# Late key-group transposes moved from the end of units 2 and 12 to behind the scores of units 3 and 13

## The chip, the cores and the metric

One core of one Trainium2 chip runs the kernel. The metric is the device time in microseconds (us) of one execution, the median of several runs. Engines are named as the profile names them: PE is TensorE (PEld its weight loads), DVE is VectorE, ACT is ScalarE, POOL is GpSimd, SP is SyncE, whose queue only issues DMAs here.

## The reference

The layer takes x of 4 x 1024 x 256 and a context of 4 x 64 x 192. It adds to x a cross attention of its normalised rows to the context (16 heads of 16), and then a feed-forward of the normalised result: a shared SwiGLU of 512 hidden columns plus the two best of eight SwiGLU experts per row, weighted by their probabilities.

```python
q = (layernorm(x) @ Wq + bq)      # 4 x 16 heads x 1024 x 16
k, v = ctx @ Wk + bk, ctx @ Wv + bv
attn = softmax(clip(q k^T / 4, -1e4, 1e4))
x = x + (attn v) @ Wo + bo
h = layernorm(x)
w, idx = top2(softmax(h @ gate_w^T)); w = w / sum(w)
x = x + swiglu(h, shared) + sum_i w_i * swiglu(h, expert[idx_i])
```

## The kernel before, in words

The 4096 rows are 32 tiles of 128. Every float32 product is made from float16 halves, a high part and the low part that is left, in three products (high x high, high x low, low x high). The making of a low part is a subtraction of two operands; most of them run on POOL.

The work has four stages. First, in eight groups of four tiles, x is normalised and projected to queries; the highest score of each row and head is found from the high halves (`row_scores` on PE, `row_max` on DVE), clipped (`clip_max` on DVE, L1114; `clip_late` on POOL, L711, for groups 6 and 7 alone), transposed on PE with four transposes (`max_t`, L1601) and copied by DVE to where PE reads it (`copy_max`, L1120). Second, attention runs in 16 units of two tiles. Third comes the shared feed-forward in 32 steps, with the routing beside it, and fourth the experts, whose rows are gathered and scattered by indirect DMAs.

There is no planner: each engine has its own program, written out in order, and engines wait for each other by semaphores. An engine waits in order, so whatever stands behind a wait waits with it. Each engine's attention stage is a function `unit(u)`, called for u = 0, 1, 2, ...:

- PE: `scores(u)` (24 small matmuls, after the exponentials of unit u-1 have read the score banks); then, four times, `weigh(u-2, r)` (probabilities times values, after the low part of those probabilities, L740, is made) and `subtract_max(u, r)` (after the clip of quarter r); then the `max_t` calls of the units that have one; last `project(u-4)` (the output projection, after the residual of unit u-5 was added, L1180).
- DVE: four clips of the scores (L1140); in units 0, 1, 3 and 13 a `copy_max`; the residual addition and moments of unit u-5; the normalisation of unit u-2 (L1152, L1160); in units 2 and up the late row maxima (L1105); in units 3 and 5 `split_lo` (L1200), the low half of a shared weight of 128 x 1024. In unit 15 it scales the second normalisation ahead of its clips.
- ACT: four exponentials (L912), casts to the high part (L919), the cast of the attention output (L964), in units 1 to 3 the high half of a weight (L905).
- POOL: in units 0 to 2 the masked keys (L661), in unit 3 `low_weight(1)` (L718), in units 2 and 12 first of all `clip_late`; then the four low parts of the probabilities (L740), and before the last of them the low part of the output of unit u-2 (L733).
- SP: the DMA transposes of the attention outputs, in order of units.

There are six buffers for exponentials and three for the halves of the probabilities, so PE, DVE and ACT can be a unit or so ahead of POOL and no more.

Group 6 holds the tiles of units 12 and 13, group 7 those of 14 and 15; `subtract_max(u)` waits for the copied maxima of its group. `max_t` of both writes bank 7, which the late scores of units 4 to 11 use too, after the copy of group 6.

Of the kernel before, what the change touches and what calls it, by code (L numbers as in the profile page):

```python
# [17 lines left out]
def build(nc, x, ctx_t, wq, bq, wk, bk, wv, bv, wo, bo, gate_t, w_all, out):  # L18
# [14 lines left out]
    NG = NT // GT  # L33
# [35 lines left out]
    with ExitStack() as ctx:  # L69
# [301 lines left out]
        def max_bank(n):  # L371

            return 6 if n < NG - 2 else 7

        def score_bank(j):

            if j >= LATE_MAX:
                return 7
            if j < WIDE_TO and j % 4 >= 2:
                return j % 2  # L380
            return 4 + j % 2

        def scores_read_for(j):

            if j >= LATE_MAX:
                return j
            return max(j - 3, 0) if j < WIDE_TO else j - 1
# [8 lines left out]
        def late_scores(u):  # L396

            if u < 2:
                return range(LATE_MAX - 8 + 4 * u, LATE_MAX - 4 + 4 * u)
            if 4 <= u < 12:  # L400
                return range(LATE_MAX + u - 4, LATE_MAX + u - 3)
            return range(0)
# [70 lines left out]
        def known(u, lag):  # L473

            return 0 <= u - lag < NU
# [1076 lines left out]
        def _(pe):  # L1552
            def mm(o, a, b, first, last, check=False):
                return pe.matmul(o, a, b, start=first, stop=last, skip_group_check=not check)  # L1554
# [19 lines left out]
            def row_scores(js):  # L1574

                for j in js:
                    t, hf = divmod(j, HF)
                    n, i = divmod(t, GT)
                    if i == 0 and hf == 0:
                        pe.wait_ge(kblk_ready, HF * (n * B // NG + 1))  # L1580
                    pe.wait_ge(qh_ready, HF * n + hf + 1)
                    if t > 0:
                        pe.wait_ge(smax_used, scores_read_for(j))
                    if j == LATE_MAX:
                        pe.wait_ge(mt_copied, NG - 1)
                    mm(bank[score_bank(j)][:, :], qx[:, 0, hf, bass.ts(t, P)],
                       k_blk[:, 0, n * B // NG, hf].rearrange("p h k -> p (h k)"),
                       True, True).then_inc(smax_ready, 1)

            def max_t(n):  # L1590
                if n < NG - 2:
                    pe.wait_ge(mcl_ready, n + 1)
                else:
                    pe.wait_ge(mcl_late, n - NG + 3)
                if n == NG - 2:
                    pe.wait_ge(scale_ready, 1)
                elif 1 <= n < NG - 2:
                    pe.wait_ge(mt_copied, n)
                for i in range(GT):
                    c = 64 * i  # L1600
                    ins = pe.transpose(bank[max_bank(n)][:, c:c + 64].bitcast(F16),  # L1601
                                       m_cl[:, n % 2, i].rearrange("p r h -> p (r h)"), ident[:, :])
                ins.then_inc(mt_ready, 1)
# [55 lines left out]
            def scores(u):  # L1659

                pe.wait_ge(ql_ready, HF * (u * UC // GC + 1))
                pe.wait_ge(klo_ready, HF * (u // UB + 1))
                if u == 0:
                    pe.wait_ge(smax_used, WIDE_TO)
                if u > 0:
                    pe.wait_ge(exp_ready, RT * u)
                for hf in range(HF):
                    for i, (a, c) in enumerate(THREE):
                        for r in range(RT):
                            rows = slice(r * RP, (r + 1) * RP)  # L1670
                            ins = mm(bank[r][:, bass.ts(hf, UC)],
                                     k_blk[rows, a, u // UB, hf, 2 * r:2 * r + 2, :].rearrange("p h k -> p (h k)"),
                                     qx[rows, c, hf, bass.ts(u, UC)], hf == 0 and i == 0, False)
                            if hf == HF - 1 and i == 2:
                                ins.then_inc(st_scored, 1)

            def subtract_max(u, r):
                pe.wait_ge(mt_copied, u * UC // GC + 1)
                pe.wait_ge(st_clipped, RT * u + r + 1)
                if u == 0 and r == 0:  # L1680
                    pe.wait_ge(neg_ready, RT + 1)
                for hf in range(HF):
                    ins = mm(bank[r][:, bass.ts(hf, UC)], neg_ind[:, r, hf].rearrange("p a k -> p (a k)"),
                             m_t[:, bass.ts(u, UC)], False, True)
                ins.then_inc(st_ready, 1)

            def weigh(u, r):

                if r == 0 and u == 0:
                    pe.wait_ge(smax_used, LATE_MAX)  # L1690
                    pe.wait_ge(vblk_ready, 2)
                    pe.wait_ge(vblk_hi, 2)
                if r == 0 and u > 0:
                    pe.wait_ge(of_ready, u)
                par, b = u % PB, u // UB
                pe.wait_ge(pl_ready, RT * u + r + 1)
                for hf in range(HF):
                    j = RT * hf + r
                    for t in range(UT):
                        c = slice(hf * UC + t * P, hf * UC + t * P + P)  # L1700
                        o = bank[4 + t][:, j * OW:j * OW + OW]
                        mm(o, p_h[:, par, r, c], v_blk_h[:, b, j, :], j == 0, False)
                        mm(o, p_l[:, par, r, c], v_blk_h[:, b, j, :], False, False)
                        ins = mm(o[:, 0:2 * D], p_h[:, par, r, c], v_blk_l[:, b, j, :], False, True)
                if r == RT - 1:
                    ins.then_inc(pv_ready, 1)

            def transpose_x2(g):

                pe.wait_ge(x2l_ready, g + 1)  # L1710
                if g == 0:
                    pe.wait_ge(exp_ready, RT * NU)
                for i in range(GT):
                    for sp_ in range(2):
                        for hf in range(HF):
                            c = (i % 2) * 256 + (sp_ * HF + hf) * 64
                            ins = pe.transpose(bank[g + (i // 2 if g == 0 else i // 2 * 2)][:, c:c + 64].bitcast(F16),
                                               x2_hl[g][:, i, sp_, bass.ts(hf, P)], ident[:, :])
                ins.then_inc(x2p_ready, 1)

            def project(u):

                pe.wait_ge(ot_got[u % 2], 16 * UT * (u // 2 + 1))
                if u == 0:
                    pe.wait_ge(bo_split, UT)
                    pe.wait_ge(wo_lo, 1)
                    pe.wait_ge(mt_copied, NG - 2)
                if u >= 1:
                    pe.wait_ge(y_added, u)
                mm(bank[6][:, :], ones_h[:, :], bo_hl.rearrange("p t c -> p (t c)"), True, False)  # L1730
                for t in range(UT):
                    for i, (a, c) in enumerate(THREE):
                        for hf in range(HF):
                            ins = mm(bank[6][:, bass.ts(t, C)], o_t[:, u % 2, t, c, hf],
                                     wo_hl[:, a, hf], False, i == 2 and hf == HF - 1)
                ins.then_inc(y_ready, 1)
# [25 lines left out]
            def unit(u):  # L1762
                if known(u, 0):
                    scores(u)
                row_scores(late_scores(u)[:2])
                for r in range(RT):
                    if known(u, 2):
                        weigh(u - 2, r)
                    if known(u, 0):
                        subtract_max(u, r)  # L1770
                if u < 2:
                    row_scores(late_scores(u)[2:])
                if u == 0:
                    max_t(NG - 3)
                if u == 2:
                    max_t(NG - 2)
                if u == 12:
                    max_t(NG - 1)
                if u == NU + 1:
                    transpose_x2(0)  # L1780
                if known(u, 4):
                    project(u - 4)

            run_units(unit, 2)

            def count():
# [201 lines left out]
```

## Time and profile before

| what | value |
|---|---|
| median of 3 runs | 668.1 us (667.45 to 671.68) |
| the profiled execution: its own time | 669.82 us |
| its span | 668.1 us |
| PE busy | 579.2 us, 87% of the span |
| POOL busy | 392.9 us, 59% |
| DVE busy | 425.0 us, 64% |
| ACT busy | 344.2 us, 52% |
| mean granted TensorE clock | 0.957 of full speed |

The busy shares are means over four stages with different limits. Attention lies between about 78 and 205 us of the span; there PE is the least loaded of the four engines in many slices, and it is that stretch that has to be read by itself. All starts below are in us from the span's start, durations in us, unless a column says ns.

### The profile page before, as it was taken

The numbers are of one execution on the slowest core, as the hardware profiler recorded it, in microseconds if no ns is written. First come the engines' busy times: TensorE is split into PE (matmuls) and PEld (weight loads), VectorE is DVE, ScalarE is ACT, GpSimd is POOL, SyncE is SP. The second block draws the span as 40 slices with busy tenths as digits, with TensorE's granted clock in tenths as the row PEclk, the third lists the DMA queues.
The fourth block names the chain that finished last, engine by engine and source line by source line (L and its number), as shares of the span: only waits on it lengthen the run. The fifth ranks groups of instructions, "written<-read, shape, count | busy, mean of one in ns | idle before, by whom it ended". The sixth has DMA issues, their size and how long they took to land.

```text
span 668.1 us, 15449 instructions
## 1 busy us (share of the span) xinstructions
PE 579.2 (87%) x5212; PEld 407.9 (61%) x5212; DVE 425.0 (64%) x928; ACT 344.2 (52%) x572; POOL 392.9 (59%) x333
## 2 busy tenths in 40 slices
PE   3598774897789989998979999999999999999980
PEld 1243333676565555554546778788888787888760
DVE  5998969999786662999963444544554544444440
ACT  3988585789688853644454333333333333333430
POOL 5599796999861133421372546666657665747643
PEclk9999987999879998998999999999999999999996
DMA  8453501143126799783564646666655657755533
GB/s 261 99 79 78 143 1 34 32 114 82 32 50 198 194 204 278 220 140 97 154 127 81 108 79 99 96 109 98 102 86 106 97 102 91 107 91 86 103 43 38
DMA packets 121102, 72.44 MB, mean 108 GB/s; under 512 B 91779, under 2 KB 114246, under 8 KB 121030
## 3 DMA queue, kind: packets, MB, share of 16 engines
q1 hardware_dynamic: 101974, 44.01, 28.5%
q0 software_dynamic: 19056, 27.43, 24.9%
q8 instruction: 49, 0.80, 0.5%
q14 instruction: 23, 0.19, 0.1%
HBM read 29.47 MB, written 22.15 MB: 77 GB/s over the span
## 4 chain that ended last, share of the span: by engine, by line
PE 43%; DVE 18%; POOL 12%; issue 11%; DMA 9%; ACT 4%; SPq 2%; POOLq 0%; ACTq 0%; DVEq 0%
PE bank L1554 42%; DMA out<-w_stage,map_i 7%; POOL arena L740 6%; POOL arena L733 2%; DVE bank L1452 2%; DVE arena L1068 2%; POOL out L764 1%; DVE hidden L1444 1%; DVE arena L1105 1%; SPq L553 1%; DVE bank L1140 1%; DMA qx<-arena 1%; PE bank L1921 1%; POOL qx L751 1%; POOL arena L647 1%
## 5 line engine op out<-in xcount | busy, mean ns | idle before, releaser
L1554 PE MATMUL bank<-qx,arena 128*128 128x256 f16 (+1 forms) x1584 | 154.4, 278 | 3.1 <-DVE arena L1105 1.1
L764 POOL DMA_INDIRECT out<-w_stage,map_i x71 | 113.6, 1600 | 73.4 <-DMA out<-w_stage,map_i 43.1
L1554 PE MATMUL bank<-arena 128*128 128x34 f16 (+5 forms) x1282 | 116.1, 233 | 38.9 <-DVE bank L1140 16.7
L1554 PEld LDWEIGHTS bank<-qx,arena 128*128 (+1 forms) x1584 | 125.1, 98 | 22.0 <-issue 7.6
L1523 DVE TENSOR_TENSOR hidden<-bank,hidden 128x512 f32<-128x512 f32 x71 | 49.1, 691 | 107.9 <-ACT hidden L1037 107.9
L1554 PEld LDWEIGHTS bank<-arena 128*128 128x128 f16 (+1 forms) x1282 | 73.3, 102 | 72.3 <-issue 35.9
L1037 ACT ACTIVATE hidden<-bank 128x512 f32<-128x512 f32 x71 | 42.4, 597 | 125.2 <-PE bank L1554 125.2
L751 POOL DMA_INDIRECT qx<-rows_d,map_i x71 | 74.4, 1047 | 54.2 <-DVE lane_w L1515 29.2
L1554 PE MATMUL bank<-arena,w_stage 128*128 x852 | 104.8, 273 | 1.3 <-ACT w_stage L1043 1.2
L1554 PE MATMUL bank<-qx,w_sh 128*128 128x512 f16 x384 | 92.5, 390 | 3.4 <-ACT qx L925 1.7
L1554 PEld LDWEIGHTS bank<-arena,w_stage 128*128 128x128 f16 x852 | 81.8, 98 | 18.4 <-issue 4.5
L1554 PE MATMUL bank<-arena,qx 128*128 (+1 forms) x316 | 83.0, 387 | 4.4 <-DVE arena L1105 3.6
L740 POOL TENSOR_TENSOR arena<-hidden,arena 128x512 f16<-128x512 f32 x64 | 73.6, 1174 | 15.4 <-ACT arena L919 15.0
L718 POOL TENSOR_TENSOR arena<-w_stage,arena 128x1024 f16<-128x1024 f32 x12 | 26.1, 2173 | 91.4 <-ACT arena L905 91.4
L1542 DVE TENSOR_TENSOR w_stage<-hidden,w_stage 128x512 f16<-128x512 f32 x71 | 49.4, 696 | 44.4 <-ACT w_stage L1049 44.4
L1554 PEld LDWEIGHTS bank<-qx,w_sh 128*128 128x128 f16 x384 | 37.8, 100 | 46.5 <-DVE hidden L1444 5.1
L1049 ACT CAST w_stage<-hidden 128x512 f16<-128x512 f32 x71 | 43.9, 619 | 38.6 <-DVE hidden L1523 36.3
L1554 PEld LDWEIGHTS bank<-arena,qx 128*128 128x128 f16 x316 | 30.9, 98 | 43.2 <-issue 14.4
L912 ACT ACTIVATE hidden<-bank,arena 128x512 f32<-128x512 f32 x64 | 40.4, 688 | 29.6 <-PE bank L1554 25.7
L1554 PE MATMUL bank<-w_sh,hidden 128*128 128x256 f16 x384 | 48.5, 278 | 5.0 <-ACT x_sb L1019 4.8
L1140 DVE TENSOR_SCALAR bank<-bank 128x512 f32<-128x512 f32 x64 | 39.9, 690 | 11.4 <-PE bank L1554 11.4
L1554 PEld LDWEIGHTS bank<-w_sh,hidden 128*128 128x128 f16 x384 | 37.1, 99 | 14.9 <-issue 5.2
(194 smaller groups left out, 710.6 us busy)
## 6 DMA issues: line engine op xcount, KB each, us to landing
w_stage<-in_w_all SPq DMA_DIRECT2D x27, 512.0 KB, 4.1
out<-x_sb POOLq DMA_DIRECT2D x16, 512.0 KB, 6.8
x_sb<-in_x SPq DMA_DIRECT2D x8, 512.0 KB, 7.5
rows_d<-arena SPq DMA_DIRECT2D x8, 512.0 KB, 4.0
qx<-rows_d,map_i POOLq DMA_INDIRECT x71, 3.2
qx<-qx SPq DMA_TRANSPOSE x71, 3.7
out<-w_stage,map_i POOLq DMA_INDIRECT x71, 4.0
arena<-arena SPq DMA_TRANSPOSE x56, 2.5
```

The costliest lines, as they stand in the source:

```text
L718: pool.tensor_tensor(w[:, 1], w_stage[:, q % 4, :], w[:, 0], ALU.subtract).then_inc(w_lo[q % 4], 1)
L733: pool.tensor_tensor(o_hl[:, v % 2, :, 1], o_f[:, v % 2], o_hl[:, v % 2, :, 0], ALU.subtract).then_inc(ol_ready, 1)
L740: pool.tensor_tensor(p_l[:, u % PB, r], p_f[:, k % FB], p_h[:, u % PB, r], ALU.subtract).then_inc(pl_ready, 1)
L751: pool.indirect_dma_start(out=gathered(r), out_offset=None, in_=rows_d, in_offset=bass.IndirectOffsetOnAxis(ap=map_i[:, 0, i:i + 1], axis= ...
L764: pool.indirect_dma_start(out=out, out_offset=bass.IndirectOffsetOnAxis(ap=map_i[:, 1, i:i + 1], axis=0), in_=y_sb[:, r], in_offset=None, ...
L912: act.activation(p_f[:, k % FB], bank[r][:, :], ACT.Exp, scale=exp_scale).then_inc(exp_ready, 1)
L1037: act.activation(act_g[:, k % 2], bank[k % 2][:, :], ACT.Silu).then_inc(sp_silu, 1)
L1049: act.copy(h_sp[:, k % 3, 0], h_f[:, k % 2]).then_inc(sp_hh, 1)
L1140: dve.tensor_scalar(bank[r][:, :], bank[r][:, :], CLIP, -CLIP, ALU.min, ALU.max).then_inc(st_clipped, 1)
L1523: dve.tensor_tensor(h_f[:, k % 2], bank[2 + k % 2][:, :], act_g[:, k % 2], ALU.mult).then_inc(sp_h, 1)
L1542: dve.tensor_tensor(h_sp[:, k % 3, 1], h_f[:, k % 2], h_sp[:, k % 3, 0], ALU.subtract).then_inc(sp_hl, 1)
L1554: return pe.matmul(o, a, b, start=first, stop=last, skip_group_check=not check)
```

## The change

In PE's program alone, `max_t` of group 6 (`NG - 2`) is called in unit 3 behind `scores(3)` instead of in unit 2 behind the last `subtract_max`, and `max_t` of group 7 (`NG - 1`) in unit 13 behind `scores(13)` instead of in unit 12 behind the last `subtract_max` and ahead of `project(8)`. With each go the wait for POOL's late clip, the four transposes and the signal for DVE's copy. Nothing else is changed.

```diff
             def unit(u):
                 if known(u, 0):
                     scores(u)
+                if u == 3:
+                    max_t(NG - 2)
+                if u == 13:
+                    max_t(NG - 1)
                 row_scores(late_scores(u)[:2])
                 for r in range(RT):
                     if known(u, 2):
...
                 if u == 0:
                     max_t(NG - 3)
-                if u == 2:
-                    max_t(NG - 2)
-                if u == 12:
-                    max_t(NG - 1)
                 if u == NU + 1:
                     transpose_x2(0)
```

## Rows read from the trace of the kernel before

**Rows 1.** List of waits, 75 to 205 us: who <- whom: us, times, longest

```profile
PE bank L1601 <- POOL arena L711: 6.1, 2, 3.8
```

**Rows 2.** PE's timeline at unit 2: start, us, instructions, [idle before <- releaser]

```profile
98.32 0.40 PE L1601 MATMUL bank<-ident,arena 128*128 128x128 f16 x4 [3.75 <-POOL arena L711]
```

**Rows 3.** Chain of waits, 90 to 130 us: start, us, what

```profile
97.21 1.05 POOL arena L711
...
110.37 1.11 POOL arena L740
111.48 5.94 issue
```

**Rows 4.** POOL's timeline, units 3 to 5

```profile
103.81 2.12 POOL L718 TENSOR_TENSOR w_sh<-w_stage,w_sh 128x1024 f16<-128x1024 f32 x1
105.89 3.37 POOL L740 TENSOR_TENSOR arena<-hidden,arena 128x512 f16<-128x512 f32 x3
109.22 1.15 POOL L733 TENSOR_TENSOR arena<-arena 128x512 f16<-128x512 f32 x1
110.33 1.15 POOL L740 TENSOR_TENSOR arena<-hidden,arena 128x512 f16<-128x512 f32 x1
117.46 3.39 POOL L740 TENSOR_TENSOR arena<-hidden,arena 128x512 f16<-128x512 f32 x3 [5.97 <-ACT arena L919]
...
128.49 1.16 POOL L740 TENSOR_TENSOR arena<-hidden,arena 128x512 f16<-128x512 f32 x1
```

**Rows 5.** DVE's timeline, units 3 to 5

```profile
104.10 8.47 DVE L1200 TENSOR_TENSOR w_sh<-w_stage,w_sh 128x1024 f16<-128x1024 f32 x1
112.49 2.48 DVE L1140 TENSOR_SCALAR bank<-bank 128x512 f32<-128x512 f32 x4
...
124.18 2.22 DVE L1200 TENSOR_TENSOR w_sh<-w_stage,w_sh 128x1024 f16<-128x1024 f32 x1
```

**Rows 6.** Line 1200 alone, its later uses: ns min/median/max, first and last start

```profile
L1200 DVE TENSOR_TENSOR arena<-w_stage,arena x12: 1217/1224/3875, 237.3 to 345.7; 128x1024 f16<-128x1024 f32 x12
```

**Rows 7.** Chain of waits, 160 to 200 us

```profile
164.78 1.04 POOL arena L711
...
166.26 3.43 PE bank L1554 x32
```

**Rows 8.** PE's timeline, units 11 to 13

```profile
158.06 0.38 PE L1554 MATMUL bank<-arena,ones_h 128*128 128x512 f16 x1 [0.21 <-DVE x_sb L1180]
...
159.68 0.83 PE L1554 MATMUL bank<-qx,arena 32*128 32x256 f16 x24
...
161.39 2.17 PE L1554 MATMUL bank<-arena 128*128 128x256 f16 x44 [0.48 <-DVE bank L1140]
165.87 0.40 PE L1601 MATMUL bank<-ident,arena 128*128 128x128 f16 x4 [2.31 <-POOL arena L711]
...
168.19 1.47 PE L1554 MATMUL bank<-qx,arena 32*128 32x256 f16 x24
```

**Rows 9.** DVE's timeline, units 11 to 13

```profile
157.24 0.68 DVE L1180 TENSOR_TENSOR x_sb<-x_sb,bank 128x512 f32<-128x512 f32 x1
...
160.54 2.49 DVE L1140 TENSOR_SCALAR bank<-bank 128x512 f32<-128x512 f32 x4
162.94 0.68 DVE L1180 TENSOR_TENSOR x_sb<-x_sb,bank 128x512 f32<-128x512 f32 x1
...
169.69 2.49 DVE L1140 TENSOR_SCALAR bank<-bank 128x512 f32<-128x512 f32 x4 [3.95 <-PE bank L1554]
```

**Rows 10.** Windows: length, five engines' busy us (instructions), granted clock, DMA share, GB/s

```profile
163.00:164.00 1.00, 0.56 (x13) 0.28 (x9) 0.96 (x3) 1.00 (x3) 1.00 (x2) 1.00 0.00 0
...
168.00:169.00 1.00, 1.00 (x18) 0.61 (x20) 0.00 (x0) 0.00 (x0) 1.00 (x2) 0.50 0.00 0
```

**Rows 11.** POOL's timeline, units 13 and 15

```profile
174.01 3.39 POOL L740 TENSOR_TENSOR arena<-hidden,arena 128x512 f16<-128x512 f32 x3 [2.63 <-ACT arena L919]
...
188.67 3.39 POOL L740 TENSOR_TENSOR arena<-hidden,arena 128x512 f16<-128x512 f32 x3 [3.02 <-ACT arena L919]
```

## The prediction

> **What bounds the kernel now.** I read the list of waits first, for the attention units alone: TensorE's four small transposes (line 1601) wait twice for GpSimd's late clip (line 711), 6.1 us in all [rows 1]. That is the only thing that the change can give back, so each of the two places has to be read by itself, and the question at both is whether anybody else waits for TensorE there.
>
> The first place is the end of unit 2. TensorE's timeline shows 3.75 us of idle time before the transposes at 98.32 [rows 2]. But the chain of waits does not go through TensorE here: it runs along GpSimd, from the clip at 97.21 to the end of its last subtraction of unit 3 at 110.37 + 1.11 = 111.48 [rows 3]. GpSimd is behind and works without a break. Then come 5.94 us that the chain can't name. VectorE's timeline names them: split_lo(0), a subtraction of 128x1024, stands there from 104.10 for 8.47 us, to 112.57, and only then does the clip of unit 4 start (112.49) [rows 5]. Undisturbed, twelve others of its shape have a median of 1.224 us [rows 6]. It ends 1.09 us after GpSimd fell idle, so in effect it ran only when GpSimd had nothing left: it let GpSimd's rows from 105.89 to 111.48 pass [rows 4]. GpSimd's next subtraction needs the exponentials of unit 4, thus that late clip, and so GpSimd stands idle 5.97 us before 117.46 [rows 4].
>
> The second place is the end of unit 12. There the chain does leave GpSimd through the transposes: clip from 164.78, then TensorE for 3.43 us, transposes aside [rows 7], then VectorE's clips of unit 13 at 169.69 [rows 9]. TensorE's idle time before its transposes is 2.31 us [rows 8]. Here it is on the path.
>
> **The change, part by part.** It takes four transposes, one wait and one signal out of the end of units 2 and 12 and puts the same behind the scores of units 3 and 13. No instruction, DMA or byte is added; GpSimd's, ScalarE's and SP's orders are untouched, and VectorE's copy of the result already stands in units 3 and 13, behind four clips, 2.49 us [rows 9].
>
> *Units 2 and 3.* What the moved wait lets go is scores(3). The transposes hold them until after 98.32; at most they gain TensorE's whole idle time, 3.75 us [rows 2], less what ScalarE's exponentials of unit 2 still need. Queued behind the wait in its new place are the weighing of unit 1 and the subtraction of unit 3's maxima; they still wait for the end of the clip, 98.26 [rows 3], so TensorE keeps part of the stall. Whatever VectorE and ScalarE gain, it ends at split_lo(0): VectorE reaches it earlier and waits there until GpSimd's fixed load runs out at 111.48. Nothing in that load waits for unit 3's earlier scores, as GpSimd has no gap [rows 3, 4]. Gain taken: 0. Bounds: 0 if split_lo waits as before, 4.9 us if it gets its turn early (first rival).
>
> How this stands to a rule: in the rows split_lo(0), asked for during GpSimd's subtraction of 103.81 to 105.93, was passed over by five GpSimd instructions; split_lo(2), at 124.18, took 2.22 us and so waited for about one [rows 4, 5]. The Trainium skill, page "SBUF — State Buffer", section "SBUF: two separate sides", says that a VectorE instruction with two SBUF inputs and a GpSimd instruction share a pair of ports that whichever starts first holds for its whole instruction, while the other is blocked until that ends. By that, split_lo(0) would have run at 105.93, and would in the changed kernel run after the first GpSimd instruction that it meets: the first rival, 659.8. The case of 2.22 us agrees with the page, the one of 8.47 us does not, and here the measurement decides.
>
> *Units 12 and 13.* Without the wait, TensorE goes from the last subtraction of unit 12 (row at 161.39) to project(8). The additions of the residual, which release project, stand at 157.24 and 162.94, so a unit without such a wait takes 5.70 us [rows 9]. In unit 11 project stood at 158.06 [rows 8] and so comes at 158.06 + 5.70 = 163.76 (its residual is done at 162.94 + 0.68 = 163.62). Scores follow project by 159.68 - 158.06 = 1.62, at 165.38, and the clips follow scores by 160.54 - 159.68 = 0.86, at 166.24. Before, they start at 169.69: 3.45 us later [rows 8, 9]. Of this 2.34 is the wait. The other 1.11 is TensorE's clock: after the idle time the granted clock fell to 0.50 (1.2 GHz) in the microsecond from 168, where it was 1.00 (2.4 GHz) from 163 [rows 10], and scores took 1.47 instead of 0.83 us [rows 8]. In a normal unit, with idle times of about half a microsecond before the subtractions [rows 8], it does not fall; I take all 3.45, lower bound 2.34 if the clock falls anyway.
>
> In its new place the wait costs nothing: scores(13) would end at about 166.2, the late clip at 164.78 + 1.04 = 165.82 [rows 7]. The transposes take 0.40 us, and behind them stands the 0.48 us that TensorE waits for the first clip of a unit [rows 8]; were that cover gone, they would cost 0.40.
>
> Does it reach the end? GpSimd is busy up to 171.38 and then idle 2.63 us before unit 13 and 3.02 us before unit 15 [rows 11]. The first gap takes at most 2.63 of the 3.45; the rest stays a lead of VectorE and TensorE, and the second gap, made by VectorE's scale of the second normalisation, takes it. After that the shared and expert stages hang on the end of attention, so they move as a whole.
>
> Sum: 0 + 3.45 + 0 = 3.45 us. The profiled span is 668.10 and becomes 664.65; that execution's own time, 669.82, becomes 666.4. The median of the three runs shown is 668.1, 1.7 below that own time. 668.1 - 3.45 = **664.7 us**, a gain of 0.5%. Bounds of this case: 663.7 (the runs scatter 0.65 below their median, and a little may get through at unit 3) to 666.4 (only the 2.34, and 0.65 more).
>
> **Rivals.** *One: split_lo(0) gets an early turn.* Asked for up to 3.75 us earlier, it meets another moment of GpSimd's queue. If it runs between two GpSimd instructions, GpSimd gives up 1.09 us but its 5.97 us of idle time close: 4.88 more, 668.1 - 3.45 - 4.88 = 659.8. For it: split_lo(2) was served after one instruction [rows 5]. Against: five refusals in a row in exactly this stretch, with the same GpSimd instructions behind. Chance 0.18. By the Trainium skill's page above it would be the sure case.
>
> *Two: the gain is taken back later.* The shared stage loads weights and stores x by DMA, and if a transfer, not attention, set its pace, the lead would end there: 668.1, or 667 if part survives. Against: these transfers are issued behind signals of the same stages, and nearly all start after attention. Chance 0.12.
>
> *Three, slower than before: split_lo(2) loses its turn.* It was served at the first boundary, at about 125.3 [rows 5]. Unit 4 starts from the same state, but hundredths of a microsecond may decide this. If it waits until GpSimd runs out in unit 5, that is 128.49 + 1.16 less the 0.98 that GpSimd then doesn't wait, 128.67 [rows 4], plus 1.09: 129.76 instead of 126.40, 3.36 late, and after so long an idle time TensorE's clock falls, another 1.11 as in unit 13. 668.1 - 3.45 + 4.47 = 669.1. It decides as soon as more than one GpSimd instruction passes. Chance 0.06.
>
> **Numbers.** My own case has 0.60, the rivals 0.18, 0.12 and 0.06, 0.04 is for what I did not think of. About 1% (6.7 us) is what a measurement of this kernel can tell from no change. Only rival one goes beyond it, below 661.4: faster 0.17, within 1% 0.80, slower 0.03. The range goes from 659.6, which takes in rival one, to 667.8, which takes in part of rival two and leaves out its rest, rival three and slips, under 0.2. Most of the chance lies on one side; the likeliest case alone has 663.7 to 666.4.
>
> **What would show it.** Right: no idle time of TensorE ahead of project(8), scores of unit 13 in 0.83 us, GpSimd's gap before unit 13 near zero and the one before unit 15 still there but shorter; scores(3) two to three us earlier, split_lo(0) longer than 8.47 us by its earlier start and still ending near 112.57, unit 4's clips at the same 112.5. Wrong: a split_lo(0) of 2 to 3 us, unit 4's clips near 107 (rival one); the end of attention 3.4 us earlier but the end of the kernel not (rival two); split_lo(2) beyond 4 us (rival three); a clock of 0.50 in unit 13 in spite of the closed gap (then 2.3 instead of 3.45).

## The result, and the profile after

The changed kernel takes 660.17 us (median of 12 runs, 654.84 to 670.15) against 667.89 us before (12 runs, 660.89 to 671.68); the ratio is 0.9873, 95% interval [0.9831, 0.9915]. It is faster by 7.7 us; I had forecast 3.45 us and "within 1%". The profiled execution has a span of 655.0 us (656.74 its own time), 13.1 less than before. Ratios compare only the runs of each kernel within 1.5% of its fastest; beside after_third, before_again, before_giveway and after_giveway (below) two runs of the kernel before, at 657 us, put most of its others out of that, so these four are read by its median there, 667.98 us.

Two places had to be read. First unit 3, PE's, DVE's and POOL's timelines of the changed kernel (start, us, instructions, idle before and its releaser; these are the columns of all timelines below; a row of split_lo starts when VectorE asks, so its duration holds the wait for its turn):

```profile
97.92 0.84 PE L1554 MATMUL bank<-qx,arena 32*128 32x256 f16 x24 [0.87 <-ACT hidden L912]
99.10 0.40 PE L1601 MATMUL bank<-ident,arena 128*128 128x128 f16 x4 [0.34 <-POOL arena L711]
99.33 2.46 PE L1554 MATMUL bank<-arena 128*128 128x34 f16 x56
```

```profile
102.60 2.00 DVE L1200 TENSOR_TENSOR w_sh<-w_stage,w_sh 128x1024 f16<-128x1024 f32 x1
104.62 2.49 DVE L1140 TENSOR_SCALAR bank<-bank 128x512 f32<-128x512 f32 x4
```

```profile
102.37 1.15 POOL L733 TENSOR_TENSOR arena<-arena 128x512 f16<-128x512 f32 x1
103.48 2.13 POOL L740 TENSOR_TENSOR arena<-hidden,arena 128x512 f16<-128x512 f32 x1
```

split_lo(0) takes 2.00 us, not 8.47 [rows 5]: it asks at 102.60, is served when POOL's instruction ends at 103.52, and the POOL instruction at 103.48 is stretched to 2.13 us, 0.98 more than its kind takes. The clips of unit 4 start at 104.62 instead of 112.49, and POOL's gap of 5.97 us before unit 4 [rows 4] is gone. The second split, at 117.42, is served in the same way and takes 1.40 us.

Then units 12 and 13, PE's timeline of the changed kernel, which answers to [rows 8]:

```profile
154.65 0.83 PE L1554 MATMUL bank<-qx,arena 32*128 32x256 f16 x24
...
160.35 0.83 PE L1554 MATMUL bank<-qx,arena 32*128 32x256 f16 x24
161.12 0.40 PE L1601 MATMUL bank<-ident,arena 128*128 128x128 f16 x4
```

Scores of unit 13 follow those of unit 12 by 5.70 us (before: 168.19 - 159.68 = 8.51), at full clock, with the transposes right behind them and no idle time.

To set kernels side by side without the later stages, I measure **attention** in each profile from the first clip of unit 0 (L1140) to DVE's first product of the shared stage (L1452): before 206.32 - 78.28 = 128.0 us, after 197.69 - 79.18 = 118.5. So 9.5 us of the 13.1 are made there; the other 3.6 lie behind it, where the programs are the same. From the first to the last such product the shared stage took 146.9 us before and 144.1 after, but in a second profile of each (before_again and after_third, below) it took 142.5 and 147.8. This spread of some 5 us between executions of one program is not the change's.

### The profile page after: what moved, and what is told of

Same layout as the page of the kernel before. It is cut to its first block, busy times and chain, and to the rows that moved or that the text cites. A ratio compares the mean times of both kernels' runs of the same rounds, so it can differ in the third digit from the quotient of the medians.

```text
span 655.0 us, 15449 instructions
## 1 busy us (share of the span) xinstructions
PE 576.5 (88%) x5212; PEld 407.5 (62%) x5212; DVE 419.7 (64%) x928; ACT 344.2 (53%) x572; POOL 393.5 (60%) x333
## 4 chain that ended last, share of the span: by engine, by line
PE 56%; DVE 19%; POOL 7%; ACT 6%; issue 6%; DMA 3%; SPq 2%; POOLq 0%; ACTq 0%; DVEq 0%
PE bank L1554 54%; DVE bank L1140 3%; POOL arena L740 2%; DVE bank L1452 2%; DVE hidden L1444 2%; POOL arena L647 2%; PE bank L1921 1%; ACT arena L835 1%; DMA arena<-arena 1%; POOL arena L661 1%; POOL qx L654 1%; DMA qx<-arena 1%; DVE arena L1416 1%; DVE arena L1105 1%; DVE arena L1200 1%
## 5 line engine op out<-in xcount | busy, mean ns | idle before, releaser
L1554 PEld LDWEIGHTS bank<-qx,arena 128*128 (+1 forms) x1584 | 125.1, 98 | 24.3 <-issue 10.1
L1554 PE MATMUL bank<-qx,w_sh 128*128 128x512 f16 x384 | 90.8, 385 | 3.2 <-DVE hidden L1444 1.6
L1140 DVE TENSOR_SCALAR bank<-bank 128x512 f32<-128x512 f32 x64 | 40.0, 692 | 8.6 <-PE bank L1554 8.5
```

The costliest lines, as they stand in the source:

```text
L1140: dve.tensor_scalar(bank[r][:, :], bank[r][:, :], CLIP, -CLIP, ALU.min, ALU.max).then_inc(st_clipped, 1)
```

## The experiments

The forecast had unit 13 right and unit 3 wrong, so the runs are about split_lo(0). All edits are to the kernel before unless it says "changed", and are shown in short. In their profiles line numbers may be shifted by a few.

**One half of the change at a time.**

```diff
 # only6: group 6's transposes in unit 3; only7: group 7's in unit 13
+                if u == 3:  max_t(NG - 2)      # only6
-                if u == 2:  max_t(NG - 2)      # only6
+                if u == 13: max_t(NG - 1)      # only7
-                if u == 12: max_t(NG - 1)      # only7
```

> Only group 6's transposes are moved (unit 2 to unit 3); group 7's stay at the end of unit 12. Theory A (the gain beyond the forecast came from VectorE's split_lo(0), which in the changed kernel is asked for at another moment of GpSimd's queue and gets its turn at the next instruction boundary): split_lo(0) takes 1.3 to 2.3 us instead of 8.47, unit 4's clips start near 105 instead of 112.5, TensorE's idle time before the transposes of unit 12 is still 2 to 2.4 us; time 4.9 us below the kernel before, about 0.993 of it. Theory C (the extra gain is made in or behind unit 13): no gain that can be seen, split_lo(0) about 8.5 us or without meaning for the time.

> Only group 7's transposes are moved (unit 12 to unit 13); group 6's stay at the end of unit 2. Theory A: split_lo(0) is asked for at the same moment as in the kernel before and takes about 8.5 us again; scores of unit 13 follow those of unit 12 by 5.7 instead of 8.5 us; time 3.45 us below the kernel before, about 0.995 of it. Theory C: nearly the whole gain of the change, about 0.987. Theory B (chance decides at each boundary who gets the turn): split_lo(0) anything between 1.3 and 8.5 us here, whatever was moved.

only6: 667.36 us, 0.9952 [0.9921, 0.9983]; only7: 667.74 us, 1.0003 [0.9972, 1.0035]. PE's timelines of units 12 and 13, only6 and then only7:

```profile
161.90 0.83 PE L1554 MATMUL bank<-qx,arena 32*128 32x256 f16 x24
...
168.08 0.40 PE L1601 MATMUL bank<-ident,arena 128*128 128x128 f16 x4 [2.30 <-POOL arena L711]
...
169.93 0.83 PE L1554 MATMUL bank<-qx,arena 32*128 32x256 f16 x24
```

```profile
162.40 0.83 PE L1554 MATMUL bank<-qx,arena 32*128 32x256 f16 x24
...
168.11 0.83 PE L1554 MATMUL bank<-qx,arena 32*128 32x256 f16 x24
168.87 0.40 PE L1601 MATMUL bank<-ident,arena 128*128 128x128 f16 x4
```

Moving group 7 closes the gap of unit 13: 5.71 us between the scores instead of 8.03. That is 2.3, not 3.45, since the scores behind the wait took 0.83 here and 1.47 in the first profile: the clock's share of the term comes in some executions only. The median doesn't show the gain; attention, from one profile each, does (126.7 in only7 against 128.2 in before_again). And in only6, whose program is the changed kernel's up to unit 12, split_lo(0) was passed over by seven POOL instructions:

```profile
102.69 10.00 DVE L1200 TENSOR_TENSOR w_sh<-w_stage,w_sh 128x1024 f16<-128x1024 f32 x1
```

Theory A, as I had it, fell: the order of the program alone does not fix the turn.

**The changed kernel and the kernel before once more.** No edits.

> The changed kernel once more, since moving group 6 alone left split_lo(0) at 10 us although its program is the same up to unit 12. Theory A (the order of the program decides who gets the turn): split_lo(0) takes about 2 us again, time near 660, 0.988 of the kernel before. Theory B (chance or small shifts between executions decide): split_lo(0) is either 2 us or 8 to 10 us here, and the times of the runs lie in two groups some 5 us apart or smear over both; with 10 us the time is 3.45 below the kernel before, about 664.5, 0.995.

> The changed kernel a third time. Theory B: split_lo(0) is either near 2 us with a time near 660 or 8 to 10 us with a time near 664.5, and the median lies between the two that were measured, 0.987 and 0.997 of the kernel before. If it lies outside, something else differs.

> The kernel before once more, as a kernel of its own beside itself. Ratio 1.000 within 0.3%; split_lo(0) 8.4 us in most executions; runs below 663, if any, are ones where it got its turn.

after_again: 666.27 us, 0.9967 [0.9934, 1.0001]; after_third: 665.33, 0.9956 [0.9888, 1.0023]; before_again: 668.20, 1.0084 [1.0040, 1.0127]. split_lo(0) was passed over in both changed kernels (9.90 and 9.93 us). The runs of after_third lie in two groups, five from 656.4 to 660.0 and seven from 664.5 to 670.9. The kernel before may have a second outcome too, though a rare one: of its 70 runs beside the three sets of the changed kernel, two lie at 657.2 and 657.6, 10 us below their median and as low as the kernel that needs no turn (zero_before, below); none of them was profiled, so this is not shown. What tells the executions apart is seen in PE's timeline of after_again,

```profile
97.57 0.84 PE L1554 MATMUL bank<-qx,arena 32*128 32x256 f16 x24 [1.01 <-ACT hidden L912]
100.29 0.61 PE L1601 MATMUL bank<-ident,arena 128*128 128x128 f16 x4 [1.88 <-POOL arena L711]
100.69 3.06 PE L1554 MATMUL bank<-arena 128*128 128x34 f16 x56
```

in its DVE timeline,

```profile
104.64 9.90 DVE L1200 TENSOR_TENSOR w_sh<-w_stage,w_sh 128x1024 f16<-128x1024 f32 x1
```

and in windows of one microsecond (length, busy us of PE, PEld, DVE, ACT and POOL with instructions, granted clock, DMA share, GB/s), after_again:

```profile
101.00:102.00 1.00, 1.00 (x24) 0.82 (x21) 0.36 (x1) 0.30 (x1) 1.00 (x2) 0.50 0.07 16
```

and the first profile of the changed kernel:

```profile
100.00:101.00 1.00, 1.00 (x29) 0.96 (x25) 1.00 (x3) 1.00 (x2) 1.00 (x2) 1.00 0.00 0
```

In after_again the scores of unit 3 come early, PE then stands 1.88 us in the moved wait, the granted clock is at 0.50 (1.2 GHz) behind it, and weighing and subtracting, queued there, take 3.06 instead of 2.46 us. DVE's normalisation waits for them, so split_lo(0) is asked for later in POOL's row: 4.41 us behind the end of the late clip instead of 3.56 in the first profile. There the scores of unit 2 had been slow, those of unit 3 came later, and PE waited 0.34 us at full clock (1.00, 2.4 GHz). Counted from the first clip of unit 0, the scores of unit 3 start at 20.37 us before, 18.74 in the first profile of the changed kernel and 17.33 in after_again, and split_lo(0) is asked for at 25.82, 23.42 and 24.40: in this pair of profiles the larger head start is the one that is lost again.

**No turn needed.** The two splits write zeros.

```diff
-                    split_lo(0)   # unit 3;  split_lo(2), unit 5, alike
+                    zero_lo(0)    # the same wait and signal, memset(w[:, 1], 0.0) for the subtraction
```

> The kernel before, with the two split_lo of the attention units (0 and 2) replaced by writing zeros into the low halves of these two weights, so that VectorE reads nothing for them and needs no turn; the low parts of shared weights 0 and 2 are left out of the result. Theory A and B alike (the 5.97 us of GpSimd's idle time in unit 4 are made by the wait for the turn): unit 4's clips start near 105, GpSimd's gap before unit 4 shrinks below 1.5 us, time 5 to 7 us below the kernel before, 0.990 to 0.993. If the gap has another cause, it stays near 6 us and the time within 1 us.

> The changed kernel with the same two split_lo replaced by writing zeros (the low parts of shared weights 0 and 2 are left out). With no turn to be won or lost, the change is worth what unit 13 gives, plus the head start of unit 3 as far as nothing swallows it: theory A and B: 3.45 us below the same edit of the kernel before, at most 5, thus 0.983 to 0.988 of the kernel before. If the change's gain had nothing to do with the turn, it is about 7.7 below the same edit of the kernel before.

658.65 us, 0.9851 [0.9819, 0.9883], and 655.34, 0.9808 [0.9772, 0.9843]. Without the wait for the turn the kernel before takes 9 us less, more than the 5 to 7 that I had expected, and POOL has no gap before unit 4. Writing zeros spares more than the lost turn, though: VectorE's row is 0.48 us instead of 1.22, and no POOL instruction is stretched. The medians differ by 3.3 us, but in attention the two profiles are alike (117.8 and 118.0): in zero_after PE meets another wait in unit 10, 1.44 us for the DMA of the transposed output before 145.31, which may be why. So this pair does not settle what the moved transposes gain once no turn is lost; the next pair gives 2.9 us in attention and 2.5 in the median.

**Giving way on purpose.**

```diff
                 if u == 3:
+                    pool.wait_ge(w_lo[0], 1)
                     low_weight(1)
```

> The kernel before, with one wait more: GpSimd's low_weight(1) in unit 3 first waits for split_lo(0), so that VectorE gets its turn in every execution. Theory B (whether split_lo(0) gets its turn between GpSimd's instructions differs from execution to execution, and a lost turn costs about 4.9 us): split_lo(0) ends within 1.2 us of the end of GpSimd's last subtraction of unit 2 or of its own start, GpSimd's gap before unit 4 falls from 6 to below 2 us, time about 4.9 us below the kernel before, 0.990 to 0.994. If the lost turn was not what cost, the time stays within 1.5 us.

> The changed kernel with the same wait. Theory B: the change is worth the 3.45 us of unit 13 on top of the 4.9: about 659.5, 0.986 to 0.990 of the kernel before, 3 to 4 us below the kernel before with the same wait, and its runs scatter less than those of the changed kernel. Rival (the change's larger gain in its first measurement is its own): 7 to 8 us below the kernel before with the same wait.

before_giveway 662.36 us and after_giveway 659.88, 5.6 and 8.1 below the kernel before (667.98); the ratios are 0.9998 [0.9947, 1.0049] and 0.9959 [0.9907, 1.0011]. They lie 2.5 us apart (expected 3 to 4), and each scatters over 8 to 9 us instead of the 14.6 of after_third. In the kernel before, POOL stands 2.21 us for it,

```profile
109.33 2.13 POOL L718 TENSOR_TENSOR w_sh<-w_stage,w_sh 128x1024 f16<-128x1024 f32 x1 [2.21 <-DVE w_sh L1201]
```

and has no other gap before 149 us; attention takes 121.3 us instead of 128.0. In the changed one POOL does not need to wait, as split_lo(0), asked for at 102.88, was served before; attention takes 118.4.

**Which moment is served?** Four edits of the kernel before shift the request or what POOL does meanwhile.

```diff
 # low1_halves: low_weight(1) as two instructions
-                pool.tensor_tensor(w[:, 1], ...)
+                pool.tensor_tensor(w[:, 1, 0:512], ...); pool.tensor_tensor(w[:, 1, 512:1024], ...)
 # ask_late: six small statistics ahead of the split
+                    for i in range(6): dve.bn_stats(spare[:, i], x_sb[:, NT - 1, :])
                     split_lo(0)
 # ask_early: behind copy_max instead of behind normalise, unit 3
+                if u == 3: split_lo(0)
                 if known(u, 5): rows_of(u - 5)
 # before_gap: a break for POOL behind the late clip of unit 2
                         clip_late(NG - 2 if u == 2 else NG - 1)
+                        if u == 2: pool.wait_ge(w_hi, 2)
```

> The kernel before, with GpSimd's low_weight(1) of unit 3 made as two subtractions of 512 columns instead of one of 1024, so that VectorE asks for split_lo(0) during an instruction of the usual length. Theory A1 (VectorE loses its turn because it asks during that long instruction): split_lo(0) is served at the next boundary, 2 us or less; unit 4's clips near 106, time about 4.9 us less. Theory A2 (what counts are the GpSimd instructions that follow, not the one during which it asks): split_lo(0) stays at about 8.5 us and the time as before.

> The kernel before, with six small statistics of one tile (about 0.4 us each, one SBUF input, result unused) on VectorE ahead of split_lo(0), so that it is asked for some 2.5 us later, near 106.6, during one of GpSimd's subtractions for the probabilities, behind low_weight(1). Theory A1: it is served at the next boundary, 2.2 us or less, unit 4's clips near 108, time 3 to 4.9 us below the kernel before. Theory A2: passed over again until GpSimd runs out near 111.5, so it takes about 6 us, and the time stays. Theory B: either.

> The kernel before, with split_lo(0) asked for right behind the copy of group 6's maxima instead of behind the normalisation, at about 102.8 instead of 104.1, nothing of TensorE moved. Theory A (the moment decides, ahead of GpSimd's low_weight(1) it is served): split_lo(0) about 2 us, unit 4's clips near 106, time 4 to 5 us below the kernel before. Theory B: 2 us or 8 to 10 us.

> The kernel before, with a short break forced on GpSimd in unit 2: behind the late clip it waits for ScalarE's high half of weight 1 (ready near 99.0, GpSimd gets there near 98.2, so some 0.8 us of idle time). split_lo(0) is asked for at about 104.1 as before, during low_weight(1). Theory F (VectorE gets its turn as long as GpSimd has worked for less than about 18 us since it last stood idle or gave way, 17 instructions; later it is passed over until GpSimd runs out): asked for 5 us behind the break, split_lo(0) is served at the end of low_weight(1), 2 to 3 us, unit 4's clips near 107; time 4.9 - 0.8 = 4.1 us below the kernel before, 0.992 to 0.996. Theory E (the place in GpSimd's row decides): passed over as before, 8.4 us, time 0 to 1 us above the kernel before.

low1_halves 667.42 us, 0.9986 [0.9950, 1.0022]; ask_late 666.88, 0.9984 [0.9956, 1.0012]; ask_early 663.85, 0.9916 [0.9883, 0.9948]; before_gap 666.02, 0.9947 [0.9909, 0.9985]. In the profiles of the first three the split was passed over, whatever POOL instruction it met: 7.95, 6.40 and 7.27 us, by six, four and four instructions, each time until POOL stood idle. So neither the long instruction nor the one that follows it is the reason. ask_early's split:

```profile
104.62 7.27 DVE L1200 TENSOR_TENSOR w_sh<-w_stage,w_sh 128x1024 f16<-128x1024 f32 x1
```

ask_early gained all the same: five of its twelve runs are below 661.6, and in the profile POOL's gaps before unit 4 are 2.88 and 2.02 instead of 5.97. before_gap asks in the same place as ask_early, during POOL's last subtraction of unit 2, and is served; POOL's break:

```profile
98.90 3.38 POOL L742 TENSOR_TENSOR arena<-hidden,arena 128x512 f16<-128x512 f32 x3 [0.80 <-ACT w_sh L907]
```

and its split:

```profile
103.99 1.60 DVE L1202 TENSOR_TENSOR w_sh<-w_stage,w_sh 128x1024 f16<-128x1024 f32 x1
```

What differs is the time since POOL's last break, 5.1 against 18.8 us. The median of before_gap is only 1.3 us lower where 4.1 were expected; what its slower runs lose I can't say.

**Asking earlier, which is also the way to a better version.**

```diff
 # before_u2, after_u2 (of the changed kernel): split_lo(0) at the end of DVE's unit 2
-                if u == 3: split_lo(0)
+                if u == 2: split_lo(0)
 # after_ask_early: the changed kernel with the edit of ask_early
 # after_both_early: the same, and split_lo(2) a unit earlier
-                if u == 5: split_lo(2)
+                if u == 4: split_lo(2)
```

> The kernel before, with split_lo(0) moved on VectorE from the end of unit 3 to the end of unit 2, where VectorE stands idle for 4.5 us until TensorE's scores of unit 3. Theory E (what decides is where in GpSimd's row of instructions the turn is asked for: ahead of the last subtraction of unit 2 it is served at the next boundary, from then on it is passed over until GpSimd runs out): split_lo(0) 2.2 us or less, unit 4's clips near 106, time 4.9 us below the kernel before, 0.991 to 0.994, nothing lost elsewhere. Theory B (chance at each boundary): passed over here too in part of the executions, up to 16 us, time within 2 us of the kernel before or above it.

> The changed kernel with split_lo(0) at the end of VectorE's unit 2. Theory E: always served, whatever clock TensorE has in unit 3; time 3.45 below the same edit of the kernel before, 659 to 660, 0.987 to 0.989 of the kernel before, runs within 655 to 664 and none in a second group near 668. Theory B: two groups as in the changed kernel.

> The changed kernel with split_lo(0) asked for behind the copy of group 6's maxima in unit 3, about 2 to 4 us earlier than in the changed kernel, still behind the scores of unit 3. Theory E: it is now ahead of GpSimd's last subtraction of unit 2 in the slow-clock executions too, so 2.2 us or less; time 659 to 660.5. Theory B: two groups.

> The changed kernel with split_lo(0) asked for behind the copy of group 6's maxima, once more, since its first median rests on six runs. Theory F: split_lo(0) and split_lo(2) below 2.3 us, time 658 to 661, 0.984 to 0.989 of the kernel before. split_lo(2) is asked for about 16 us behind the last break, close to the limit, so a few runs may lose that turn and be 4 to 5 us slower.

> The changed kernel with split_lo(0) behind the copy of the maxima in unit 3 and split_lo(2) at the end of VectorE's unit 4 instead of 5, both where VectorE stands idle and within 16 us of GpSimd's last break. Theory F: both served in every execution, 1.2 to 2.3 us each; time 657 to 660, 0.983 to 0.988 of the kernel before, no second group. Theory B: two groups.

before_u2 667.25 us, 1.0003 [0.9972, 1.0034]; after_u2 664.53, 0.9944 [0.9918, 0.9971]; after_ask_early 659.96, 0.9851 [0.9791, 0.9911], and again 659.78, 0.9878 [0.9829, 0.9926]; after_both_early **658.20, 0.9846 [0.9811, 0.9881]**, the lowest median of a version that computes everything, 9.1 us below the kernel before; with 7 runs it is not clear of after_ask_early, nor of after_giveway at 659.88. before_u2 is the clearest miss, and after_u2 (659 to 660 expected) missed in the same way. DVE's timeline:

```profile
95.62 1.92 DVE L1200 TENSOR_TENSOR w_sh<-w_stage,w_sh 128x1024 f16<-128x1024 f32 x1
...
118.59 6.37 DVE L1200 TENSOR_TENSOR w_sh<-w_stage,w_sh 128x1024 f16<-128x1024 f32 x1
```

and POOL's:

```profile
129.90 3.38 POOL L740 TENSOR_TENSOR arena<-hidden,arena 128x512 f16<-128x512 f32 x3 [6.03 <-ACT arena L919]
```

split_lo(0) is served, POOL therefore has no gap in unit 4 and works on, and now split_lo(2) is passed over and the same gap of 6 us opens before unit 6. A lost turn had been followed by a break, and the break had served the next request. The second run of after_ask_early shows the same (split_lo(2) 8.08 us). In after_both_early both are early and both are served (1.29 and 1.32 us). Its profiled execution was all the same its slowest, 665.59 us: attention took 117.2 us there, but the shared stage 147.9.

The profiles in one table. "Since break" is from the start of POOL's first instruction behind its last idle time of over 0.2 us, or from the end of the last split that it gave way to, up to the request.

| kernel | split_lo(0), us | since break | split_lo(2), us | since break | attention, us |
|---|---|---|---|---|---|
| before / again | 8.47 / 7.81 | 19.9 / 20.6 | 2.22 / 1.98 | 6.7 / 1.4 | 128.0 / 128.2 |
| only6 | 10.00 | 18.4 | 1.98 | 1.4 | 128.2 |
| only7 | 8.40 | 20.0 | 1.98 | 1.4 | 126.7 |
| low1_halves | 7.95 | 20.7 | 1.98 | 1.4 | 127.9 |
| ask_late | 6.40 | 22.0 | 1.98 | 1.4 | 128.4 |
| ask_early | 7.27 | 18.8 | 2.16 | 6.8 | 125.1 |
| before_gap | 1.60 | 5.1 | 1.41 | 11.7 | 121.9 |
| before_u2 | 1.92 | 11.2 | 6.37 | 21.1 | 125.6 |
| before_giveway | 1.22 (POOL waits) | - | 1.41 | 11.8 | 121.3 |
| after | 2.00 | 17.7 | 1.40 | 12.8 | 118.5 |
| after_again | 9.90 | 18.5 | 1.98 | 1.4 | 126.3 |
| after_third | 9.93 | 18.5 | 1.98 | 1.4 | 126.0 |
| after_giveway | 2.01 | 17.7 | 1.41 | 12.8 | 118.4 |
| after_u2 | 1.92 | 11.2 | 8.07 | 19.3 | 123.7 |
| after_ask_early / 2 | 1.30 / 1.29 | 15.0 / 15.0 | 1.41 / 8.08 | 16.1 / 16.2 | 117.2 / 123.4 |
| after_both_early | 1.29 | 15.0 | 1.32 | 7.3 | 117.2 |
| zero_before / zero_after | - | - | - | - | 117.8 / 118.0 |

That giving way counts like a break is itself a reading of these rows: by idle time alone, five requests that were served would stand at 18.4 to 32.5 us. It was on record before before_gap and after_both_early ran, which hold two of the five.

## Why the prediction was right or wrong

- **The step that failed** is the term for units 2 and 3, "Gain taken: 0", with the reason that split_lo(0) "waits there until GpSimd's fixed load runs out". In the profile of the changed kernel it did not wait, and its rival, "split_lo(0) gets an early turn", came true, to which I had given 0.18. I had one profile of a kernel in which the turn was lost and took its outcome for a property of the program. In after_again, after_third and only6 the step came out as written (9.9 to 10.0 us, unit 4's clips where they had been), and the time was then 665.3 to 667.4. So the wrong part is the certainty: the changed kernel has two outcomes, and in the two profiles compared less than 1 us at unit 3 lies between them (asked for 3.56 against 4.41 us behind the late clip).
- **The price of the rival** was 4.88 us. From the first clip of unit 0 to that of unit 12 the first pair of profiles gives 82.26 - 76.33 = 5.93, so the rival was about 1 us too cheap: I had left GpSimd's later gap of 0.99 us, in unit 6, in place, and it closed as well. Its time, 659.8, is 0.4 from the median of 660.17, which is partly luck: the 12 runs most likely hold both outcomes (three of them lie above 668). Over all three sets of the changed kernel, 36 runs, the median is 664.4, against 667.9 for the 70 runs of the kernel before beside them. That these 3.5 us are my own case's 3.45 is luck as well, as it is the middle of a mixture: in attention the profiles give about 2 us where the turn was lost and 9.5 where it was won.
- **The step on units 12 and 13** held in the first pair: clips of unit 13 behind those of unit 12 by 9.15 us before and 5.70 after, 3.45 as worked out. Its split into 2.34 for the wait and 1.11 for the clock matters, for the clock's part is not in every execution: in before_again the distance is 8.06, the gain 2.36. That the first pair gave the full 3.45 was a matter of which execution of the kernel before was profiled. A part of that goes back later. In only7 the granted clock falls to 0.50 once more between 195 and 198 us, and the way from the clips of unit 15 to the shared stage is 22.6 us, against 22.0 in before_again.
- **"In its new place the wait costs nothing"** is right in unit 13. For unit 3 I had written that TensorE "keeps part of the stall", but gave that no price: behind stalls of 1.88 us (after_again, only6) and 1.28 us (after_third) the granted clock was at 0.50, behind 0.34 us (the first profile) at 1.00. The length of the stall alone does not decide, as behind 2.32 us in unit 12 of before_again it stayed at 1.00. The lower clock costs 0.6 us on the weighing, and with it the request comes 18.5 instead of 17.7 us behind GpSimd's break.
- **GpSimd's gaps**: before unit 13 none, before unit 15 2.51 us (before: 2.63 and 3.02 [rows 11]), as foreseen; but the second gap is 2.51 in before_again too, without the change, so its getting shorter is not the change's.
- **The rule that decides rival one.** The Trainium skill, "SBUF — State Buffer", section "SBUF: two separate sides", says that whichever of the two starts first holds the shared ports for its whole instruction, and that the other is blocked. Taken to mean that VectorE runs next, behind one GpSimd instruction, it can be set against the 35 requests of the last section. Where a request came within 15.0 us of GpSimd's last break, all twenty agree with it. From 18.4 us on all eleven differ: four to seven GpSimd instructions passed. Between 16.1 and 17.7 us three agree and one does not.
- **Rival two** (given back later) and **rival three** (split_lo(2) loses its turn) did not come in the first profile. Rival three's mechanism did, in before_u2, after_u2 and after_ask_early_2, each time with split_lo(0) served ahead of it; in the first profile of after_ask_early both were served.

Shown are the lost turn as the cause of GpSimd's gap (before_giveway, zero_before: the gap goes when the turn is not needed) and the two outcomes of one program. That the time since the break decides is a reading of the table and of the pair ask_early and before_gap, and it is not the whole: in the two profiles of after_ask_early the same request, 16.1 and 16.2 us behind the break, was served once and passed over once. Time and the number of GpSimd instructions grow together in these rows and were not told apart, and what in the chip counts either is open. Open is also why the first 12 runs of the changed kernel were mostly of the faster kind (nine of them below 664 us) and those of after_again mostly not (three); the chips differ in part (after_again chip 6, after_third chip 14), but on chip 14 alone after_third has both kinds.

## What to carry to other kernels

Before a gain is priced at zero because a later wait swallows it, ask whether that wait is the same in every execution; one instruction seven times as long as its kind beside another that is not says that it may not be, and then the forecast has two centres. In this kernel a VectorE subtraction with two SBUF operands, beside a GpSimd that works without a break, did best where VectorE was idle and GpSimd had lately stood still, and the two such subtractions had to be placed together, since serving one took away the break that had served the next. A wait moved to a better place should be checked for what its stall does to TensorE's clock there.

## What the runs showed of the hardware

In 35 requests of this kind (18 profiles, GpSimd at work at the request), VectorE's 128x1024 subtraction was served at the next instruction boundary, 1.3 to 2.3 us in all, in each of the 20 that came up to 15.0 us after GpSimd's last break (idle time over 0.2 us, or a split that it gave way to); between 16.1 and 17.7 us three were served and one not; from 18.4 us on none of eleven was, and they took 6.4 to 10.0 us and ended 1.1 us after GpSimd ran out of work.
